# Four plain accumulators for all 16 experts, and a new order of VectorE's work between them

**Profile.** How to read it: one execution, slowest core, us unless ns; L and a number is a source line. 1 busy time by engine, 2 the same in 40 slices (tenths; PEclk the granted TensorE clock), 3 DMA queues, 4 the chain that set the end, 5 groups by cost and what they waited for, 6 DMA issues and landing times. The chain is left out here.

```text
span 680.0 us, 10823 instructions
## 1 busy us (share of the span) xinstructions
PE 563.1 (83%) x3464; PEld 461.6 (68%) x3464; DVE 444.0 (65%) x1117; ACT 283.5 (42%) x522; POOL 402.6 (59%) x394
## 2 busy tenths in 40 slices
PE   5999999994889988699999999999999999990000
PEld 4788888873556646588887898778887788880000
DVE  2888988886668885654565555655556565555395
ACT  3455555544667843332433232332323323320065
POOL 1133333322456665757777777777777777867474
PEclk9999999996889998799999999999999999996555
DMA  6132223322999774632334442344449535883765
GB/s 212 48 94 79 76 77 92 93 62 65 140 289 268 233 216 140 169 87 82 110 127 133 132 124 80 116 128 132 132 135 296 162 97 162 207 185 27 166 191 153
DMA packets 137950, 93.80 MB, mean 138 GB/s; under 512 B 23859, under 2 KB 126387, under 8 KB 137909
## 3 DMA queue, kind: packets, MB, share of 16 engines
q1 hardware_dynamic: 125456, 70.13, 37.1%
q0 software_dynamic: 12160, 23.09, 12.5%
q10 hardware_dynamic: 292, 0.07, 0.0%
HBM read 54.46 MB, written 38.80 MB: 137 GB/s over the span
## 5 line engine op out<-in xcount | busy, mean ns | idle before, releaser
L515 POOL DMA_INDIRECT picking<-rows,idx x128 | 122.5, 957 | 38.9 <-issue 38.6
L528 POOL DMA_INDIRECT rows<-work,idx x104 | 103.9, 999 | 43.4 <-issue 28.6
L928 DVE TENSOR_TENSOR hT<-work,bank 128x512 f32<-128x512 f32 x128 | 87.6, 685 | 60.0 <-PE bank L1225 48.6
L1255 PE MATMUL bank<-work,hT 128*128 128x128 f32 x1024 | 119.3, 275 | 0.0
L1255 PEld LDWEIGHTS bank<-work,hT 128*128 128x128 f32 x1024 | 118.0, 192 | 1.3
L664 ACT ACTIVATE work<-bank 128x512 f32<-128x512 f32 x128 | 76.6, 599 | 100.4 <-PE bank L1225 100.1
L1223 PE MATMUL bank<-xgTh,wguh 128*128 128x512 f32 x256 | 103.8, 406 | 17.2 <-DVE hT L928 17.1
L1225 PE MATMUL bank<-xgTh,wgul 128*128 128x512 f32 x256 | 100.5, 393 | 0.0
L1224 PE MATMUL bank<-xgTl,wguh 128*128 128x512 f32 x256 | 100.4, 392 | 0.0
L953 DVE TENSOR_TENSOR xgTl<-bank,xgTh 128x512 fp32r<-128x512 f32 x32 | 22.1, 692 | 79.7 <-ACT xgTh L674 79.7
L1223 PEld LDWEIGHTS bank<-xgTh,wguh 128*128 128x128 f32 x256 | 48.4, 189 | 36.3 <-issue 20.4
(11 more groups left out here) (172 smaller groups left out, 1018.5 us busy)
## 6 DMA issues: line engine op xcount, KB each, us to landing
rows<-zeros SPq DMA_DIRECT2D x24, 512.0 KB, 5.7
rows<-work SPq DMA_DIRECT2D x32, 256.0 KB, 2.4
work<-in_wgu SPq DMA_DIRECT2D x16, 512.0 KB, 3.6
work<-rows SPq DMA_DIRECT2D x16, 512.0 KB, 4.7
work<-in_xT SPq DMA_DIRECT2D x16, 256.0 KB, 2.8
work<-in_x SPq DMA_DIRECT2D x16, 256.0 KB, 3.1
work<-in_wd SPq DMA_DIRECT2D x16, 256.0 KB, 3.5
rows<-X SPq DMA_DIRECT2D x8, 512.0 KB, 5.1
```

The source lines that it names most:

```text
L515: pool.indirect_dma_start(out=xg[:, e % NXG, a, 0:last - first], out_offset=None, in_=rows[acc_of(e) // 2 if carries(e) else 0], in_offset ...
L528: pool.indirect_dma_start(out=table, out_offset=where, in_=eo[:, e % 2, a, :], in_offset=None, element_offset=at).then_inc(s_scat[acc_of(e ...
L928: dve.tensor_tensor(hT[:, k % IC, part], gg[:, k % 2], psUU[k % 2][:, :], ALU.mult).then_inc(s_h, 1)
L1255: last = pe.matmul(psX[h][:, a * D:(a + 1) * D], hT[:, m, chunk], wd_s[:, q, m, :], start=(m == 0), stop=(m == IC - 1))
```

**Old kernel.**

| | before |
|---|---|
| time, median of 3 runs | 679.96 us |
| profiled execution, own time / span | 681.83 / 680.0 us |
| busy: PE, DVE, ACT, POOL | 563.1, 444.0, 283.5, 402.6 us |
| adding scatters of experts 13 to 15 (L531) | 24, mean 1798 ns |
| share of the chain that ended last | POOL 6% (all L531), DVE 4%, PE 3%, DMA 2% |

**Reference program.**

```python
scores = softmax(flat_x @ gate_w.T, axis=-1).T
topk_weight, topk_idx = top_k(scores, C)                 # 16 experts x 1024 tokens
xg = flat_x[topk_idx]                                    # gather
h = gelu(einsum('ecd,eid->eci', xg, Wg)) * einsum('ecd,eid->eci', xg, Wu)
eo = einsum('eci,edi->ecd', h, Wd) * topk_weight[..., None]
flat_out = zeros_like(flat_x).at[topk_idx.reshape(-1)].add(eo.reshape(-1, d))
shared = (gelu(x @ Sg.T) * (x @ Su.T)) @ Sd.T
x = layernorm(x + flat_out + shared)
```

**Modification.** All experts from 3 on carry and scatter plainly, expert e to accumulator e % 4. The loads of accumulators 0, 1 and 2 (`sums`, `more`, `late`) wait for experts 12, 13 and 14, and accumulator 3, that of expert 15, is loaded last. The adds of `more` move from experts 13 to 15 to the end of expert 15 and behind it, and each late load has a semaphore of its own. In VectorE's order, the first half of the outputs of expert b stands ahead of the `xgTl` of the next expert; the second half goes to the next round, behind k = 1; `weights_low(0)` moves from k = 0 to k = 2, and `first_slots` from ahead of the products to k = 3.

```diff
-CHAINED = 13
-ADDS = {13: {2: 0, 4: 1, 6: 2}, 14: {2: 3, 4: 4, 6: 5}, 15: {2: 6, 5: 7}}
+LAST_ADDS = {7: 0}
 def acc_of(e):
-    return e % NACC if e < CHAINED else 0
+    return e % NACC
 def carries(e):
-    return NACC - 1 <= e < CHAINED
+    return e >= NACC - 1
 ...
 def late_load(g):
     if g == 0:
-        sp.wait_ge(*scattered(11))
-        sp.wait_ge(s_eo, 2 * 13 + 2)
-    if g == 2:
+        sp.wait_ge(*scattered(E - 2))
+        sp.wait_ge(s_eo, 2 * (E - 2) + 2)
         sp.wait_ge(s_wlo, 2 * E)
-    if g == 6:
-        sp.wait_ge(s_eo, 2 * 14 + 2)
-    sp.dma_start(late[g], acc_tok[3][...]).then_inc(s_late, 16)
+    sp.dma_start(late[g], acc_tok[acc_of(E - 2)][...]).then_inc(s_late[g], 16)
 weights(2, 0)
-for e in range(3, 13):
+for e in range(3, E):
     weights(e, e % 2)
     down_weights(e - 1, 1 - e % 2)
-for g in range(2):
+down_weights(E - 1, 1)
+for g in range(NG):
     sum_load(g)
-...
+for g in range(NG):
+    more_load(g)
+for g in range(NG):
+    late_load(g)
 sp.wait_ge(*scattered(E - 1))
 ...
 def scatter(e):
-    if e >= CHAINED:
-        pool.wait_ge(*scattered(e - 1))
     ...
-    ... element_offset=at, compute_op=ALU.add)      # e >= CHAINED
+    ... element_offset=at)                          # all e
 # VectorE, routed(i), b = i - 3, c = i - 2
-if live(i):
-    first_slots(i + 1)
 for k in range(2 * IC):
     if live(b):
         ... hT ...
-        if k in ADDS.get(b, {}):
-            add_more(ADDS[b][k])
-    if live(c) and k == 0:
+        if b == E - 1 and k in LAST_ADDS:
+            add_more(LAST_ADDS[k])
+    if live(b - 1) and k == 1:
+        outputs(b - 1, 1)
+    if live(c) and k == 2:
         weights_low(0)
+    if live(i) and k == 3:
+        first_slots(i + 1)
 ... idx of expert i ...
+if live(b):
+    if b == E - 1:
+        add_more(1)
+    outputs(b, 0)
 ... xgTl, first half; weights_low(1); xgTl, second half ...
-if live(b):
-    for h in range(2):
-        ... outputs, half h ...
 # VectorE, behind the last routed()
+for g in range(2, 4):
+    add_more(g)
+outputs(E - 1, 1)
+for g in range(4, NG):
+    add_more(g)
 for g in range(NG):
     add_late(g)
```

More of the change, by code:

```diff
@@ L316, in program @@
         s_more = [sem(f"s_more{n}") for n in range(NSTAGE)]
-        s_filled, s_late = [sem(f"s_filled{n}") for n in range(2)], sem("s_late")
+        s_filled, s_late = [sem(f"s_filled{n}") for n in range(2)], [sem(f"s_late{g}") for g in range(NG)]
         s_wd = [sem(f"s_wd{n}") for n in range(2)]
@@ L392, in sum_load @@
                 if g == 0:
-                    sp.wait_ge(*scattered(9))
-                sp.dma_start(sums[g], acc_tok[1][:, g * FT:(g + 1) * FT, :]).then_inc(s_sums, 16)
+                    sp.wait_ge(*scattered(E - 4))
+                sp.dma_start(sums[g], acc_tok[acc_of(E - 4)][:, g * FT:(g + 1) * FT, :]).then_inc(s_sums, 16)
             def more_load(g):
                 if g == 0:
-                    sp.wait_ge(*scattered(10))
+                    sp.wait_ge(*scattered(E - 3))
                 wait(sp, s_added, g - NSTAGE + 1)
-                sp.dma_start(more[:, g % NSTAGE], acc_tok[2][:, g * FT:(g + 1) * FT, :]).then_inc(s_more[g % NSTAGE], 16)
+                sp.dma_start(more[:, g % NSTAGE], acc_tok[acc_of(E - 3)][:, g * FT:(g + 1) * FT, :]).then_inc(s_more[g % NSTAGE], 16)
@@ L402, in late_load @@
             def late_load(g):
                 if g == 0:
-                    sp.wait_ge(*scattered(11))
-                    sp.wait_ge(s_eo, 2 * 13 + 2)
-                if g == 2:
+                    sp.wait_ge(*scattered(E - 2))
+                    sp.wait_ge(s_eo, 2 * (E - 2) + 2)
                     sp.wait_ge(s_wlo, 2 * E)
-                if g == 6:
-                    sp.wait_ge(s_eo, 2 * 14 + 2)
-                sp.dma_start(late[g], acc_tok[3][:, g * FT:(g + 1) * FT, :]).then_inc(s_late, 16)
+                sp.dma_start(late[g], acc_tok[acc_of(E - 2)][:, g * FT:(g + 1) * FT, :]).then_inc(s_late[g], 16)
@@ L412, in _ @@
             weights(2, 0)
-            for e in range(3, 13):
+            for e in range(3, E):
                 weights(e, e % 2)
                 down_weights(e - 1, 1 - e % 2)
-            for g in range(2):
+            down_weights(E - 1, 1)
+            for g in range(NG):
                 sum_load(g)
[L418 to L424, removed]
-                more_load(g)
@@ L441, in load @@
                 wait(sp, s_fbns, g - FG + 1)
-                sp.dma_start(X1[:, bass.ds(g * FT, FT), :], acc_tok[0][:, bass.ds(g * FT, FT), :]).then_inc(s_fin[k], 16)
+                sp.dma_start(X1[:, bass.ds(g * FT, FT), :], acc_tok[acc_of(E - 1)][:, bass.ds(g * FT, FT), :]).then_inc(s_fin[k], 16)
             for k in range(FG):
@@ L509, in gather @@
                     pool.wait_ge(s_filled[1], 16 * 2 * NG)
-                if NACC <= e < CHAINED:
+                if e >= NACC:
                     pool.wait_ge(*scattered(e - NACC))
@@ L526, in scatter @@
                         where = bass.IndirectOffsetOnAxis(ap=idx[:, e, a:a + 1], axis=0)
[L527 to L532, removed]
+                        pool.indirect_dma_start(out=table, out_offset=where, in_=eo[:, e % 2, a, :], in_offset=None,
+                                                element_offset=at).then_inc(s_scat[acc_of(e)], 16)
             for e in range(NXG):
@@ L955, in routed, with outputs @@
                             weights_low(1)
-                if live(b):
-                    col = SAT - window(b)[0] + b
-                    first = ACC_AT[acc_of(b) % 2] - window(b)[0]
-                    own = xg[:, b % NXG]
-                    for h in range(2):
[L961 to L972, removed]
+            def outputs(b, h):
+                col = SAT - window(b)[0] + b
+                first = ACC_AT[acc_of(b) % 2] - window(b)[0]
+                own = xg[:, b % NXG]
+                wait(dve, s_eops, b * 2 + h + 1)
+                if h == 0 and b >= 2:
+                    dve.wait_ge(*scattered(b - 2))
+                if carries(b):
+                    for a in range(h * HT, h * HT + HT):
+                        last = dve.scalar_tensor_tensor(eo[:, b % 2, a, :], psX[h][:, a % HT * D:(a % HT + 1) * D], own[:, a, col:col + 1],
+                                                        own[:, a, first:first + D], ALU.mult, ALU.add)
+                else:
+                    w = own[:, h * HT:h * HT + HT, col:col + 1].broadcast_to([P, HT, D])
+                    last = dve.tensor_tensor(eo[:, b % 2, h * HT:h * HT + HT, :], psX[h][:, :].rearrange("p (a d) -> p a d", d=D), w,
+                                             ALU.mult)
+                last.then_inc(s_eo, 1)
             def add_more(g):
@@ L980, in add_late @@
             def add_late(g):
-                if g == 0:
-                    dve.wait_ge(s_late, 16 * NG)
+                dve.wait_ge(s_late[g], 16)
                 dve.wait_ge(s_added, g + 1)
```

**Outcome.** Change in run time: -2.9%.

| | before | after |
|---|---|---|
| time, median (lowest to highest) | 680.65 us (676.51 to 681.51, 4 runs) | 660.36 us (658.09 to 660.98, 4 runs) |
| profiled execution, own time / span | 681.83 / 680.0 us | 660.98 / 659.2 us |
| busy: PE, DVE, ACT, POOL | 563.1, 444.0, 283.5, 402.6 us | 559.9, 449.8, 283.4, 386.8 us |

The ratio is 0.9706, with a 95% interval of 0.9667 to 0.9746: 20 us faster.

What follows compares the result with a forecast made beforehand. The prediction took TensorE to set the expert stage's pace and VectorE to bound the last eight groups (40 us). With the first final sum at about 629 instead of 639.89, it summed 680 less 11 to near 669 us, range 658 to 679.

Steps and rivals of the forecast that it cites:

- the hole: Expert stage: TensorE waits for VectorE's hT, 17.1 us in all, because eight output operations of 2.15 us precede the first hT.
- the first gate product: Expert stage: the TensorE product of each expert said to wait for VectorE's hT, 17.1 us in all.
- about 13 of the 17 us back: Expert stage: moving VectorE's outputs returns about 13 us of TensorE's waiting for hT; its last product ends near 600, not 613.
- GpSimd falls behind by a microsecond per expert and is absorbed: Expert stage: GpSimd needs 20.4 us per carrying expert, TensorE roughly 19.4; gather buffers and last rounds without gathers absorb some 12.
- landing near 610 instead of 636: Tail: expert 15's eight adding scatters, 1.85 us each, become plain ones and land near 610 rather than 636.
- most of these 26 us: Tail: most of the 26 us from earlier scatter landing is lost again, as loads of `more` wait for VectorE's later adds.
- The forecast was 607: Tail: late loads start near 607, since loads of `more` wait for adds VectorE makes only from the end of expert 15.
- At 2.0 us each: Tail: eight late loads and the first X load, 2.0 us each, end near 627 to 629; first final sum about 629.
- The final part was taken as 40 us: End of kernel: the last eight groups, bound by VectorE, take 40 us as before.
- TensorE's end came 6 us earlier than forecast: End of expert stage: TensorE's last product was forecast to end near 600, not 613.

**Why the prediction was right, and which of its steps were off.**

The main cause: in the kernel before, VectorE computed an expert's two output halves, 2.15 us, between the last `xgTl` (low part of the next expert's turned tokens) and the first `hT` (product of gelu and up) of that next expert. TensorE's third product of each expert needs the PSUM banks that this hT frees, and waited for it, 1.5 us in most rounds in which the expert carries, 17.1 us in all. After the change the idle time ahead of these products is 0.1 us and TensorE ends at 593.65 instead of 613.04. The first final sum follows 26 to 27 us behind that end both times (behind serial scatters before, behind adds and loads after), and the kernel went from 680.65 to 660.36 us. With the outputs alone put back the kernel took 675.46 us, and TensorE waited 13.6 us for hT again. With only the two small operations `first_slots` and `weights_low(0)` put back it took 659.59 us, so their move was not needed.

The plain scatters gain nothing by themselves, but let the gain through. With them and the old order of VectorE the kernel took 680.97 us against 680.24. With the new order and the old chain of adding scatters it took 670.66 us: TensorE ended at 594.57, and VectorE stood still for 26.29 us until the last adding scatter had landed at 626.7 and the first load behind it 3.9 us later. The two parts alone give 9.6 and about 0 us, together 20. Each adding scatter takes GpSimd 1.55 us or more instead of 0.97, and the sets of experts 14 and 15 start only when the one before has landed (waits of 2.09 and 2.00 us in that run). The Trainium skill, "DMA: Bandwidth & Descriptors", section "Rules for kernel authors", has that wait as a need: an accumulating DMA reads its destination and writes it later, so that another write in between is lost. No run here left the wait out.

Point by point:

- That the hole is VectorE's outputs ahead of hT, and that the new placing closes it: right, by the two runs that put one group of operations back each. The prediction named the first gate product as the one that waits. It is the third product of an expert, held by a PSUM bank: in one round before, the products start at 552.74 and the wait ends at 557.15. So the first hT has some room: after the change it ended at 518.38 in one round, and the third product began at 518.82. This fits that `first_slots` (0.55 us), most of it in VectorE's own idle time of 0.45 us ahead of hT, costs nothing once the outputs are away.
- The size of it, "about 13 of the 17 us back", was the term that was mis-sized: TensorE's end moved by 19.4 us. All 17.1 us came back, since the new placing costs no hT any delay that TensorE sees, and 0.9 went to a new wait for a gather. The other 3 us are in TensorE's busy time, 559.9 instead of 563.1 us for the same number of products. In the records products overlap, each 0.39 us long and 0.23 us behind the one before; at each of the 15 waits this overlap of 0.16 us is lost and the product behind it lasts 0.47 us, which by an estimate is 15 times 0.24, or 3.6 us. The clock is not it: it was granted in full from 300 us to 593 in both.
- GpSimd falls behind by a microsecond per expert and is absorbed: right, but only just. A round of TensorE took 19.38 us after (430.29 less 410.91), one of GpSimd up to 20.6, and at the turning of expert 15 TensorE waited 0.9 us for a gather. With 1.65 us more per expert for GpSimd the kernel took 686.14 us, and that wait grew to 15.0 us.
- The adding scatters were put at landing near 610 instead of 636. The last plain one starts at 602.51; scatters of that stretch landed 4.9 us after their issue, which puts it by an estimate at 607. That a part of this is lost again was right, "most of these 26 us" was not: some 29 us earlier became 20, and it is the end of TensorE that decides how much.
- That the late loads (of the accumulator of expert 14) queue behind `more` (that of expert 13), whose two buffers wait for VectorE's adds, is what the trace shows: the queue waited 16.5 us for those adds, and the late loads started at 601.88. The forecast was 607, 7 us behind TensorE's end; it was 8.2. Putting two of the late loads ahead of the last two of `more` (597.56) changed nothing: 660.41 us, and 26.1 us from TensorE's end to the first final sum, with VectorE's adds now back to back ahead of it. What the tail would be with more buffers, or with loads moved to a time before TensorE's end, was not tried.
- "At 2.0 us each" was the second mis-sized term: behind 604 us the loads go at 1.5 us each, with the DMA engines full at about 347 GB/s. The three loads in 6.00 us from which 2.0 was read were loads of `more` as well. Each issue took 0.36 to 0.58 us, the second and third waited for an add of VectorE, and the third began at 586.33, as the add of 585.08 ended. So 6.00 us was the pace of the adds and not of the loads:

```profile
582.16 1.22 DVE L978 TENSOR_TENSOR work<-work 128x1024 f32<-128x1024 f32 x1
585.08 1.22 DVE L978 TENSOR_TENSOR S<-S,work 128x1024 f32<-128x1024 f32 x1
586.33 0.36 SPq L400 DMA_DIRECT2D work<-rows  x1
```

- The final part was taken as 40 us; it is 39.3 (659.2 less 619.93).

The forecast of 669 us was 9 us too high. TensorE's end came 6 us earlier than forecast, the late loads started 1 us later behind that end, and from their start to the first final sum it took 18 us instead of 22. The two large errors went the same way, and the time came within 2.4 us of the lower end of the range (658).

**What to carry to other kernels.**

Where one engine feeds the engine that sets the pace, look at what it does between its last input of one round and its first output of the next: work that nothing waits for belongs behind that output or into the gap in which it waits itself. Find out which instruction stops and for what: here it was the reuse of a PSUM bank at the third product of an expert, so the first output had a little slack. Before counting such a gain to the end, measure the other chains that end with the kernel; here one of serial scatters would have kept half of it, and removing that chain alone showed nothing. A change that brings a pace of 21.1 down to 19.4 us also uses up the room of the engine beside it (here GpSimd at up to 20.6), so a further gain per expert would have to be made there too. A rate read from several transfers in one row is a rate of transfers only if nothing held the queue between them.

**What the runs showed of the hardware that was not expected.**

- The distance from TensorE's last product to the first final sum was 25.7 to 26.3 us in the six kernels with plain scatters, although the order of the loads and the start of the late ones differed (before it was 26.9, with another cause); only the run with chained scatters and an early TensorE had 36.1 us (594.57 to 630.66).
- Loads of 512 KB in runs of 512 bytes went at about 347 GB/s (1.5 us each) with TensorE and GpSimd idle.
- Waits of TensorE of up to 1.55 us, once per expert, left its granted clock at 1.00 (300 to 600 us before). With extra work on GpSimd the clock fell behind some longer ones: 0.72 from 455 to 461 us, behind a wait of 1.92 us, where 32 down products took 5.36 us instead of 3.74, and 0.70 from 506 to 509 us, behind one of 2.02 us. Behind a wait of 1.99 us, at 484 us, it stayed at 1.00.
- Setting 128x512 f32 on GpSimd three times, each waiting for the one before, took 1.71 us, 0.57 each, against 0.20 us for 128x128 in the start-up.
